# Setup of a fused two-layer kernel: folded weights, sines and rotary tables in another order

**Trace summary.** The page is one execution under the profiler, slowest core; times in us unless marked ns, Lnnn a source line. Parts: engine busy times, 40 slices in busy tenths (PEclk is TensorE's granted clock), DMA queues, the critical chain, the costliest instruction groups (busy, mean ns, idle before and its releaser), DMA issues. The chain is left out here.

```text
span 655.9 us, 19208 instructions
## 1 busy us (share of the span) xinstructions
PE 555.2 (85%) x7475; PEld 448.0 (68%) x7475; DVE 507.4 (77%) x1200; ACT 391.9 (60%) x842; POOL 295.0 (45%) x501
## 2 busy tenths in 40 slices
PE   3588889999988788879899999999998768998860
PEld 2366677677666665768688887888886557777750
DVE  7568788788887786787788888767767787888547
ACT  1578766666654411667466676666776457866543
POOL 1325566655533322134344555464466535443325
PEclk9689999999999899989799999999999999999995
DMA  5545743212210000000000000000001123111002
GB/s 147 162 125 166 215 139 112 79 53 74 67 50 3 1 1 1 1 1 1 1 1 1 2 1 1 2 1 2 1 2 49 49 58 98 50 50 43 2 0 64
DMA packets 43097, 30.91 MB, mean 47 GB/s; under 512 B 2816, under 2 KB 41728, under 8 KB 42368
## 3 DMA queue, kind: packets, MB, share of 16 engines
q1 hardware_dynamic: 42576, 29.39, 15.8%
q10 hardware_dynamic: 432, 0.29, 0.2%
HBM read 9.49 MB, written 1.05 MB: 16 GB/s over the span
## 5 line engine op out<-in xcount | busy, mean ns | idle before, releaser
L913 DVE TENSOR_REDUCE mx<-banks 128x8 f32<-128x1024 f32 x96 | 117.2, 1220 | 41.2 <-PE banks L461 41.1
L2029 POOL TENSOR_TENSOR P<-P,rinv 128x1024 f32<-128x1024 f32 x32 | 60.9, 1902 | 73.4 <-DVE rinv L1904 73.4
L1631 PE MATMUL banks<-xT,loaded_last 128*128 128x128 f32 x512 | 68.7, 284 | 1.5 <-ACT VW L886 0.7
L1631 PEld LDWEIGHTS banks<-xT,loaded_last 128*128 128x128 f32 x512 | 62.7, 197 | 4.0 <-issue 2.0
L746 ACT ACTIVATE PT<-banks 128x1024 f32<-128x1024 f32 x48 | 49.3, 1028 | 22.8 <-PE banks L479 22.5
L746 ACT ACTIVATE P<-banks 128x1024 f32<-128x1024 f32 x48 | 49.5, 1031 | 21.9 <-PE banks L479 21.9
L1051 POOL TENSOR_TENSOR ve<-mv,eps 128x1 f32<-128x1 f32 x48 | 9.2, 192 | 117.1 <-DVE mv L966 117.1
L1787 ACT ACTIVATE QW<-banks,d_qbs,d_qs 128x128 f32<-128x128 f32 x128 | 48.2, 461 | 18.9 <-PE banks L1631 18.9
L479 PE MATMUL banks<-big,minus 64*128 64x128 bf16 x768 | 54.4, 219 | 0.0
L1900 DVE TENSOR_REDUCE rsum<-P 128x8 f32<-128x1024 f32 x32 | 39.0, 1218 | 18.9 <-ACT P L1774 18.9
L1779 ACT ACTIVATE PT<-banks 128x1024 f32<-128x1024 f32 x32 | 32.8, 1026 | 34.3 <-PE banks L1612 34.3
(11 more groups left out here) (349 smaller groups left out, 1608.2 us busy)
## 6 DMA issues: line engine op xcount, KB each, us to landing
KW<-big SPq DMA_DIRECT2D x102, 128.0 KB, 2.4
VW<-big SPq DMA_DIRECT2D x42, 128.0 KB, 2.4
loaded_last<-in_last_dram SPq DMA_DIRECT2D x2, 768.0 KB, 4.9
loaded_late<-in_late_dram SPq DMA_DIRECT2D x1, 1026.0 KB, 5.9
loaded_late<-in_late_dram SPq DMA_DIRECT2D x1, 1025.5 KB, 5.8
ctx<-in_ctxT_dram SPq DMA_DIRECT2D x1, 1024.0 KB, 5.4
QW<-in_repeat_dram SPq DMA_DIRECT2D x1, 1024.0 KB, 5.9
kmask<-in_mask_BxS_ik_dram SPq DMA_DIRECT2D x1, 1024.0 KB, 6.0
```

The lines of the kernel that those rows point to most:

```text
L913: nc.vector.tensor_reduce(sb["mx16"][:, :, 4 * g:4 * g + 4], S_ps.rearrange("p j (e k) -> p j e k", k=S), op=ALU.max, axis=AX.X).then_inc( ...
L1631: last = nc.tensor.matmul(bank[:, e * S:(e + 1) * S], weight[:, pair * 128:(pair + 1) * 128], sb["xT"][:, q, :], start=True, stop=True)
L2029: nc.gpsimd.tensor_tensor(sb["P"][:, u, :, :], sb["P"][:, u, :, :], bc(sb["rinv"][:, u, :], 2, S), ALU.mult).then_inc(p_ready, 1)
```

**Starting point.**

| | before |
|---|---|
| median of the timed runs | 657.85 us |
| the profiled execution's own time | 657.71 us |
| span of its trace | 655.9 us |
| busy: TensorE, VectorE, ScalarE, GpSimd | 555.2, 507.4, 391.9, 295.0 us |
| TensorE, first six of 40 slices, tenths busy | 3 5 8 8 8 8 |
| granted TensorE clock, first six slices, tenths | 9 6 8 9 9 9 |

**Task.**

```python
# L0 attention: 16 heads of 8, keys and values through a latent of 32
q = x @ Wq + bq
latent = x @ Wl + bl
k, v = latent @ Wk + bk, latent @ Wv + bv
attn = softmax(einsum('bihd,bjhd->bhij', q, k) * SCALE)
out = einsum('bhij,bjhd->bihd', attn, v) @ Wo + bo
x = layernorm(x + out)
# L0 cross attention: rotary angles on queries and keys
Q = Q * cos + rotate_half(Q) * sin
K = K * cos + rotate_half(K) * sin
```

**Patch.** The folded weights are copied ahead of the wait for the constants, instead of between the two halves of the angles. Both sines, and a one-element exponential behind them, are in ScalarE's slot 0. The rotary tables made from the sines move from VectorE's slot -8 to its slot 2, with a smaller count for `ALL`. TensorE waits for the tables' small part in slot 16. ScalarE copies the first pair's middle parts ahead of the queries and keys of slot -3.

```diff
-    SCALED, MARKED, ALL = 2, 13, 21
+    SCALED, MARKED, ALL, TABLES = 2, 13, 19, 21
...
             act.dma_start(sb["pos4_i"][:], self.dram["L0_ffn_position_ids_t"][0:S, :]).then_inc(self.loaded_constants, 16)
-            self.sines(act, 0)
         if t == -5:
             act.wait_ge(self.prepared, self.SCALED)
             act.wait_ge(self.copied_a, 4)
-        if t == -2:
-            act.wait_ge(self.filled, 6)
-        if t == -1:
-            self.sines(act, 1)
-            act.wait_ge(self.filled, 6)
+        if t == 0:
+            for half in range(2):
+                self.sines(act, half)
             nc.scalar.activation(sb["exp_once"][:], sb["ones"][:, 0:1], ACT.Exp)
...
         if t == 0:
             pe.wait_ge(self.prepared, self.ALL)
+        if t == 16:
+            pe.wait_ge(self.filled, 14)
...
+        if t == 2:
+            self.tables(dve)
         if t != -8:
             return
...
         dve.wait_ge(filled, 6)
 
+        self.products_out(dve)
         dve.wait_ge(self.loaded_constants, 16 * self.LOADS_CONSTANTS)
...
                 link(nc.vector.tensor_scalar(a, a, float(shift_), 3.1415925, ALU.add, ALU.min))
-                self.products_out(dve)
...
+        dve.wait_ge(prepared, self.ALL)
+
+    def tables(self, dve):
+        nc, sb, filled, prepared = self.nc, self.sb, self.filled, self.prepared
         dve.wait_ge(self.sin_done, 2)
...
         dve.wait_ge(filled, 14)
-        dve.wait_ge(prepared, self.ALL)
+        dve.wait_ge(prepared, self.TABLES)
...
+        def middle_parts(b):
+            pair = b // 2
+            act.wait_ge(rest_ready, pair + 1)
+            nc.scalar.activation(parts[:, pair % 2, 1:5:3, :], rest[:], ACT.Copy).then_inc(middle_ready, 1)
...
             if has(i):
                 exps(i, 0)
+            if setup and t == -3:
+                middle_parts(t + 3)
             if has(t + 5) and not roped(t + 5) and not even:
                 queries_and_keys_out(t + 5)
...
-            if has(t + 3) and not even:
-                pair = (t + 3) // 2
-                act.wait_ge(rest_ready, pair + 1)
-                nc.scalar.activation(parts[:, pair % 2, 1:5:3, :], rest[:], ACT.Copy).then_inc(middle_ready, 1)
+            if has(t + 3) and not even and not (setup and t == -3):
+                middle_parts(t + 3)
...
         for t in slots_of:
+            if setup and t > -8:
+                setup.vector(dve, t)
             slot(t)
```

**Forecast.** The prediction took one chain, from the turned x to the stacking DMAs, to set the start of attention. Its sum, -2.1 + 0.5 = -1.6 us on 657.85, gave 656.2 us, range 653.6 to 658.6.

**Effect.** Run time stayed within half a per cent, down by 0.47%.

The changed kernel took 657.12 us (median of 20 runs, 653.95 to 662.33); the kernel before, timed beside it, took 660.3 us (20 runs, 657.6 to 666.0). The ratio is 0.9953, with a 95% interval of 0.9934 to 0.9973: about 3.1 us less, between 1.8 and 4.4.

What follows compares the result with a forecast made beforehand.

Steps and rivals of the forecast that it cites:

- That the sine held up the copy, and that 2.1 us would come off: Startup: the first sine, ahead in ScalarE's order, delays the transposes' copy from 10.40 to 12.59; moving it takes 2.1 us off.
- That the weights' copies had to go ahead too: Startup: folded weights copied out before the angles' inputs land, so the copy starts at about 10.45 and projections follow directly.
- First scores near 23.0 us: Start of attention: first scores expected near 23.0 us instead of 25.1, from 2.1 us off the chain.
- Sines and table loads moved to the slot of the first scores: ScalarE, slot 0: two sines and probably two table loads, about 3.4 us, fill 3.75 us of idle time; priced at nothing.
- Middle parts: First pair's middle parts moved forward on ScalarE: save little, since they already start as soon as their input is ready.
- The rotary tables moved to slot 2: VectorE, slot 2: tables take about 1.2 us ahead of a row maximum with 0.66 us idle; some 0.5 us given back.
- That all later work would shift by the gain: After startup: all later work should shift with the summed gain of 1.6 us; the clock may fall differently.
- the give-back: VectorE, slot 2: the part of the moved rotary tables' time not covered by idle time, some 0.5 us lost again.

**Why the prediction was right, and which of its steps were off.**

The forecast was 1.6 us less, 656.2 us in a range of 653.6 to 658.6, by 2.1 us gained at the first copy and 0.5 us given back by the moved tables. Measured: 657.12 us and a ratio of 0.9953 (0.9934 to 0.9973), some 3.1 us less, so direction and range held and the size of the gain was low. That the time came within 0.9 us of the forecast is in part luck. It was counted from 657.85 us, the median of three runs, where twenty gave 660.3; a base 2.4 us too low and a gain 1.5 us too small nearly cancel.

The main cause of the gain, shown for the start: the first projections of attention no longer wait for the sine, which stood on ScalarE ahead of the copy of the first transposes (those of the first pair of batches), nor for the copies of the folded weights on VectorE. Counted from the first transposes, their copy starts after 0.73 instead of 2.88 us and the first projection after 1.65 instead of 3.77, 2.1 us sooner. The first scores come at 12.49 us from there, against 14.56 and 15.41 in two executions of the kernel before. The whole kernel's time bears it out: at an equal granted clock the timed executions give an estimate of 2.7 us for the change, and 1.2 or 1.3 with either wait put back, so either one costs some 1.5 of the 2.7 us. No run puts both back and leaves the rest of the change, so it stays open whether another part of the change has a share in the 2.7 us.

- That the sine held up the copy, and that 2.1 us would come off: right. With the first sine alone put back ahead of the copy, the first scores came 2.7 us later than in the changed kernel. That is more than the 2.1 us, because the weights' copies then stand ahead of the angles that the sine reads.
- That the weights' copies had to go ahead too: it was said in half a sentence, as if it only followed. It is a gate of its own. With these copies alone put back behind the angles, the copy of the transposes stayed early, but the first projection waited for VectorE, 1.7 us later, and the first scores came 1.6 us later. Either gate alone keeps most of the loss at the first scores; the 2.1 us need both moved.
- First scores near 23.0 us: they came at 20.72. Of the difference, 1.5 us is an input that landed sooner, and 0.8 us one of the DMAs that stack the score products' operands, the sixth, which landed sooner. In a second execution of the kernel before the input landed sooner still and that transfer took 2.5 instead of 3.4 us, so neither belongs to the change.
- Sines and table loads moved to the slot of the first scores (slot 0; a slot is one batch's turn in every engine's list), priced at nothing for 3.4 us: nearly right. They took 3.34 us and delayed the first values' copy by 0.3 us. The Trainium skill, ScalarE: Activation LUTs, What ACT_TABLE_LOAD costs, has a load of about 1283 ns and then a drain of about 1380. The load agrees (1.28 us, twice); no such drain shows here, as the next function starts 0.01 to 0.02 us behind each load.
- Middle parts (the second of the three bf16 parts of queries and keys) copied earlier, priced at little: right. With that move undone the first scores moved by 0.1 us.
- The rotary tables moved to slot 2, priced at 1.2 us of work and 0.5 us given back: wrong, and this is the term of the sum that failed. They took 0.8 us (31.50 to 32.30), ended before the scores for the next maximum did, and gave back nothing: slot 1 to slot 2 takes 5.48 us in the traces of both kernels (granted clock 0.69 before, 0.73 after), and 5.35 and 5.34 us in a second execution of the kernel before and with the middle parts put back (0.68 in both). Where the granted clock was full there, as with the sine or the weights put back, the tables ended 0.1 us behind the scores and the maximum still started 0.14 us behind them, as in the changed kernel. The price had been counted down from the 1.24 us that one copy took in its old place; in slot 2 it took 0.29 us. In the old place GpSimd was subtracting beside it (20.47 to 21.74 us, the copy ended at 21.89); in slot 2 GpSimd is idle until 32.83. The Trainium skill, SBUF — State Buffer, SBUF: two separate sides, calls the port pair that VectorE and GpSimd share an exclusive lock in which the loser "fully blocks"; these rows agree, 1.24 against 0.29 us.
- That all later work would shift by the gain: right up to slot 31, where the lead is 4.05 us after 4.12 in slot 4. In the profiled pair 3.7 us of it are then gone by the end, with a granted clock of 0.90 against 1.00 between 500 and 550 us. That clock is not the change's doing: a second execution of the kernel before had 0.90 too. From slot 32 to slot 47 the kernel before took 94.87 us in the one execution and 97.01 in the other, the changed one 98.55, and the variants with one edit undone 97.58 to 98.50. So 2.1 of the 3.7 us lie between two executions of one kernel; that the change has no part in the rest isn't shown.

Without the give-back the sum would have been 2.1 us less, inside the measured interval of 1.8 to 4.4. Counted from the first transposes to slot 4 the traces give 2.0 and 2.6 us against the two executions of the kernel before, close to the 2.7 us at an equal clock. The 0.4 us from there up to 3.1 are within the scatter.

**What to carry to other kernels.**

When two waits on different engines end within a microsecond of each other, taking one away can gain little: here the first scores came at most 1.3 us sooner with one gone, and 2.1 to 2.9 with both. Look for the second wait before pricing the first. Setup that nothing needs yet belongs behind the first chain, and a duration read in one place should be checked for another engine at work beside it, as GpSimd was here, before it is used as the price in another. Compare startup between traces from the landing of the last input, and not from the start of the span.

**What the runs showed of the hardware.**

- The landing of one and the same 2 KB input took 8.0, 6.5, 6.1, 6.7, 7.2 and 6.1 us in six executions, behind the same larger transfers; the start of all work moves with it, by up to 2 us.
- A 128 KB stacking transfer, one of the first twelve, landed in 2.3 to 2.5 us throughout in two of six executions; in the other four some took 2.6 to 3.0 us. The sixth took 3.4 us once and 2.4 to 2.7 us otherwise.
- The same VectorE copy of 128x256 elements took 1.24 us with a GpSimd subtraction beside it and 0.29 us without; a VectorE step on 128x128 elements, making `causal_t`, took 1.18 us with one beside it in the changed kernel and 0.22 us without in the kernel before.
- One and the same kernel took 656.32 to 665.88 us in 29 executions; a mean granted clock lower by 0.01 went with about 4 us more, an estimate from the 83 timed executions.
